# Keys of two batches at once in rounded products of 240 columns, values in rounded products, first operands in the room of late combine weights

## The edit

From batch 2 on, the keys of one duo are projected for two batches together, out of `ctxT_h` and `ctxT_l` of both, in three rounded products of 240 columns for each pair of heads; batches 0 and 1 keep their fp32 products. `k_t` grows to hold two batches. Values from batch 1 on are projected by three rounded products of 512 columns in place of one fp32 product. High and low parts of the context, Wk and Wv are made by GpSimd, ScalarE and VectorE within the first steps. Key and value chunks have a new order over the steps: in three of them a key chunk and a value chunk fall together, in others there is neither. Wk, the context and Wv now lie where the combine weights of batches 4 to 7 are put later; Wv shares the rows of `mu_nt`. The expert weights lie in the attention's memory and are loaded when the last query product is done. In the head, the loads have another order, both gate scales come by the ScalarE queue, the first activation table is loaded ahead of the wait for them, the first value chunk comes after the first scores, and TensorE's products without use (on `ident`) are spread over the wait.

```diff
-        combT_h = sb(top, "combT_h", [P, B, EC, N], F32R)
-        combT_l = sb(top, "combT_l", [P, B, EC, N], F32R)
+        combT_h0 = sb(top, "combT_h0", [P, B // 2, EC, N], F32R)
+        combT_l0 = sb(top, "combT_l0", [P, B // 2, EC, N], F32R)
...
-        w1_t = sb(top, "w1_t", [P, E, DC, H])
-        w2_t = sb(top, "w2_t", [P, EP, D])
...
+        with ExitStack() as early:
+            wk = sb(early, "wk", [P, INNER])
+            ctx_all = sb(early, "ctx_all", [M, B, KV])
+            mu_nt = sb(early, "mu_nt", [P, 5, ES])
+            wv = mu_nt[:, :, :].rearrange("p r e -> p (r e)")[:, 0:INNER]
...
+        combT_h1 = sb(top, "combT_h1", [P, B // 2, EC, N], F32R)
+        combT_l1 = sb(top, "combT_l1", [P, B // 2, EC, N], F32R)
...
-            wk = sb(attention, "wk", [P, INNER])
-            wv = sb(attention, "wv", [P, INNER])
-            ctx_all = sb(attention, "ctx_all", [M, B, KV])
+            wk_h = sb(attention, "wk_h", [P, INNER], F32R)
+            wk_l = sb(attention, "wk_l", [P, INNER], F32R)
+            wv_h = sb(attention, "wv_h", [P, INNER], F32R)
+            wv_l = sb(attention, "wv_l", [P, INNER], F32R)
             ctxT = sb(attention, "ctxT", [P, B, M])
+            ctxT_h = sb(attention, "ctxT_h", [P, B, M], F32R)
+            ctxT_l = sb(attention, "ctxT_l", [P, B, M], F32R)
...
-            k_t = sb(attention, "k_t", [P, 2, 4, M])
+            k_t = sb(attention, "k_t", [P, DUOS, 2, 2, M])
...
+            w1_t = sb(experts, "w1_t", [P, E, DC, H])
+            w2_t = sb(experts, "w2_t", [P, EP, D])
...
-        def k_chunk(i):
-            c = (i + 3) // 2
-            return c if i % 2 == 1 and 0 <= c < ND // 2 else None
+        KEYS = [(b, (2 * j, 2 * j + 1)) for b in range(2) for j in range(2)]
+        KEYS += [(b, (d,)) for b in range(2, B, 2) for d in range(DUOS)]
+        def k_part(i):
+            if i < 5:
+                return (i + 3) // 2 if i in (-1, 1, 3) else None
+            b, d = divmod(i + 3, DUOS)
+            return KEYS.index((b, (d,))) if b % 2 == 0 and b < B else None
+        def k_needed(i):
+            b, d = divmod(i, DUOS)
+            return KEYS.index((b, (d - d % 2, d - d % 2 + 1)) if b < 2 else (b - b % 2, (d,))) + 1
         def v_chunk(i):
-            c = (i + 2) // 2
-            return c if i % 2 == 0 and 0 <= c < ND // 2 else None
+            if i < 4:
+                return (i + 2) // 2 if i % 2 == 0 else None
+            q, d = divmod(i, DUOS)
+            if d == 0:
+                return 2 * q + q % 2
+            return 2 * q + d - 1 if q % 2 == 0 and d >= 2 else None
...
             sp.dma_start(x_all[:, 0, :, :], rows(x[0, :, :], P)).then_inc(x0_loaded, 16)
+            sp.dma_start(ctx_all[:, 0, :], ctx_kv[0, :, :]).then_inc(ctx0_loaded, 16)
             sp.dma_start(wk[:, 0:INNER // 2], Wk[:, 0:INNER // 2]).then_inc(wk0_loaded, 16)
             sp.dma_start(wq_raw[:, :, WQ[1]], rows(Wq, P)[:, :, WQ[1]]).then_inc(wq_loaded[1], 16)
-            sp.dma_start(wv[:, :], Wv).then_inc(wv_loaded, 16)
             sp.dma_start(wq_raw[:, :, WQ[2]], rows(Wq, P)[:, :, WQ[2]]).then_inc(wq_loaded[2], 16)
+            sp.dma_start(x_all[:, 1, :, :], rows(x[1, :, :], P)).then_inc(x1_loaded, 16)
             sp.dma_start(wk[:, INNER // 2:INNER], Wk[:, INNER // 2:INNER]).then_inc(wk_loaded, 16)
-            sp.dma_start(x_all[:, 1, :, :], rows(x[1, :, :], P)).then_inc(x1_loaded, 16)
+            sp.dma_start(wv, Wv).then_inc(wv_loaded, 16)
             sp.dma_start(ctx_all[:, 1:B, :], ctx_kv[1:B, :, :].rearrange("b m k -> m b k")).then_inc(ctx_loaded, 16)
-            sp.dma_start(x_all[:, 2:B, :, :], x[2:B, :, :].rearrange("b (t p) d -> p b t d", p=P)).then_inc(x_loaded, 16)
             sp.dma_start(wo_raw, rows(Wo, P)).then_inc(wo_loaded, 16)
             sp.dma_start(mu_raw[:, :, :], mu.rearrange("(c p) e s -> p c (e s)", p=P)).then_inc(mu_loaded, 16)
-            sp.wait_ge(mul_ready, 1)
+            sp.dma_start(x_all[:, 2:B, :, :], x[2:B, :, :].rearrange("b (t p) d -> p b t d", p=P)).then_inc(x_loaded, 16)
+            sp.wait_ge(q_done, ND)
             sp.dma_start(w1_t[:, :, :, :], w1.rearrange("e (c p) h -> p e c h", p=P)).then_inc(exp_loaded, 16)
...
-            pool.dma_start(gates[:, 0:1], g_xattn.partition_broadcast(P)).then_inc(gate0_loaded, 16)
...
+            def ctxT_halves(j):
+                first, last = CTX[j]
+                pool.wait_ge(ctxT_ready, j + 1)
+                nc.gpsimd.tensor_copy(ctxT_h[:, first:last, :], ctxT[:, first:last, :]).then_inc(ctxTh_ready, 1)
+                pool.wait_ge(ctxTh_ready, j)
+                nc.gpsimd.tensor_tensor(ctxT_l[:, first:last, :], ctxT[:, first:last, :], ctxT_h[:, first:last, :].bitcast(F32),
+                                        ALU.subtract).then_inc(ctxTl_ready, 1)
+            def wk_low():
+                pool.wait_ge(wkh_ready, 1)
+                nc.gpsimd.tensor_tensor(wk_l[:, :], wk[:, :], wk_h[:, :].bitcast(F32), ALU.subtract).then_inc(wkl_ready, 1)
...
-                if i == -1:
-                    wo_low(0)
+                if 0 <= i < 4:
+                    wo_low(i)
+                if i == 0:
                     mu_square()
-                if 0 <= i < 3:
-                    wo_low(i + 1)
+                if i == 1 or i == 2:
+                    ctxT_halves(i)
                 if i == 3:
                     mu_unit()
+                if i == 4:
+                    wk_low()
...
+            act.dma_start(gates[:, 0:1], g_xattn.partition_broadcast(P)).then_inc(gates_loaded, 16)
             act.dma_start(gates[:, 1:2], g_ffn.partition_broadcast(P)).then_inc(gates_loaded, 16)
-            act.dma_start(ctx_all[:, 0, :], ctx_kv[0, :, :]).then_inc(ctx0_loaded, 16)
             act.dma_start(wq_raw[:, :, WQ[0]], rows(Wq, P)[:, :, WQ[0]]).then_inc(wq_loaded[0], 16)
...
+            def wv_high():
+                act.wait_ge(wv_loaded, 16)
+                copy(wv_h[:, :], wv).then_inc(wvh_ready, 1)
+            def wk_high():
+                act.wait_ge(wk_loaded, 16)
+                copy(wk_h[:, :], wk[:, :]).then_inc(wkh_ready, 1)
+            def k_copy(n):
+                b, duos = KEYS[n]
+                act.wait_ge(k_done, n + 1)
+                if b < 2:
+                    copy(k_t[:, duos[0]:duos[1] + 1, :, b, :],
+                         (y_ps if n == 0 else proj_ps)[:, 0:4 * M].rearrange("p (e u m) -> p e u m", e=2, u=2)).then_inc(k_ready, 1)
+                else:
+                    act.wait_ge(scores_done, DUOS * (b - 1) + duos[0] + 1)
+                    copy(k_t[:, duos[0], :, :, :].rearrange("p u b m -> p (u b m)"), proj_ps[:, 0:4 * M]).then_inc(k_ready, 1)
...
-            act.wait_ge(gates_loaded, 16)
-            act.wait_ge(gate0_loaded, 16)
+            nc.scalar.preload_act_table_set("exp_and_others")
+            act.wait_ge(gates_loaded, 32)
             nc.scalar.activation(tanhs[:, :], gates[:, :], ACT.Tanh).then_inc(tanh_ready, 1)
             nc.scalar.preload_act_table_set("natural_log_exp_and_others")
             guess1(0)
...
             k_copy(0)
             wq_high(1)
             wq_high(2)
-            v_copy(0)
...
+                if k_part(i) is not None and v_chunk(i) is not None:
+                    k_copy(k_part(i))
...
-                if i == -1:
-                    ctxT_copy(1)
-                    wo_high(0)
                 if i == 0:
                     ctxT_copy(2)
-                if 0 <= i < 3:
-                    wo_high(i + 1)
+                    wv_high()
+                if 0 <= i < 4:
+                    wo_high(i)
+                if i == 3:
+                    wk_high()
...
-                if k_chunk(i) is not None:
-                    k_copy(k_chunk(i))
+                if k_part(i) is not None and v_chunk(i) is None:
+                    k_copy(k_part(i))
+                if i == -1:
+                    v_copy(0)
+                    ctxT_copy(1)
...
+            def wv_low():
+                dve.wait_ge(wvh_ready, 1)
+                split(wv_l[:, :], wv, wv_h[:, :]).then_inc(wvl_ready, 1)
...
+                    wv_low()
                     dve.wait_ge(munorm_done, 1)
+                    dve.wait_ge(wvl_ready, 1)
+                    dve.wait_ge(v_done, 2)
...
-            def project_k(c):
+            def project_k(n):
+                b, duos = KEYS[n]
+                pe.wait_ge(ctxT_ready, ctx_group(b) + 1)
+                if b < 2:
+                    for k in range(4):
+                        w = slice((2 * duos[0] + k) * P, (2 * duos[0] + k + 1) * P)
+                        last = nc.tensor.matmul((y_ps if n == 0 else proj_ps)[:, k * M:(k + 1) * M], wk[:, w], ctxT[:, b, :],
+                                                start=True, stop=True)
+                else:
+                    pe.wait_ge(wkl_ready, 1)
+                    pe.wait_ge(ctxTl_ready, ctx_group(b + 1))
+                    for u in range(2):
```

(87 more changed lines are left out.)

## The computation

```python
qh = (layernorm(x) @ Wq)          # (8, 256, 256) @ (256, 1024), 16 heads of 64
kh = (ctx_512 @ Wk)               # (8, 120, 128) @ (128, 1024)
vh = (ctx_512 @ Wv)               # (8, 120, 128) @ (128, 1024)
attn = softmax(einsum('bhnd,bhmd->bhnm', qh, kh) / 8)
x = x + tanh(g_xattn) * (einsum('bhnm,bhmd->bhnd', attn, vh) @ Wo + bo)
...
# soft mixture of experts: 16 experts, 16 slots each, hidden size 64
logits = einsum('bnd,des->bnes', l2norm(xn) * scale, l2norm(mu))
slot_in = einsum('bnd,bnes->besd', xn, softmax(logits, over tokens))
slot_out = gelu(slot_in @ w1 + b1) @ w2 + b2
x = x + tanh(g_ffn) * einsum('besd,bnes->bnd', slot_out, softmax(logits, over slots))
```

## Where the time went without the edit

| what | value |
|---|---|
| time, median of 3 | 326.43 us (326.42 to 327.28) |
| the profiled execution | 325.91 us, its span 323.1 us |
| granted TensorE clock, mean | 0.992 of full speed |
| TensorE busy | 308.8 us, 96% of the span |
| ScalarE busy | 242.2 us, 75% |
| VectorE busy | 206.6 us, 64% |
| GpSimd busy | 122.1 us, 38% |
| variance of the first batch ready on VectorE | 5.9 us after the span's start |
| DMA of the first columns of Wq, from the ScalarE queue | issued at 1.98 us, landed 5.5 us later |
| DMA of the expert weights w1 and w2, 1024 KB each | 11.0 us from issue to landing |
| start of the last query product, of the first expert product | 247.59 us, 270.28 us |

### One profiled run, no edit

The page is one execution under the profiler, slowest core; times in us unless marked ns, Lnnn a source line. Parts: engine busy times, 40 slices in busy tenths (PEclk is TensorE's granted clock), DMA queues, the critical chain, the costliest instruction groups (busy, mean ns, idle before and its releaser), DMA issues.

```text
span 323.1 us, 7774 instructions
## 1 busy us (share of the span) xinstructions
PE 308.8 (96%) x2771; PEld 267.1 (83%) x2771; DVE 206.6 (64%) x525; ACT 242.2 (75%) x890; POOL 122.1 (38%) x123
## 2 busy tenths in 40 slices
PE   7689999999999999999999999999999998988985
PEld 7668888798988898889888988898889886877975
DVE  1364458876697749874987498749743962586242
ACT  0759697896988788878896889688968885847441
POOL 1178354243624342434244424442444243102333
PEclk9889999999999999999999999999999999999999
DMA  6980000190000000000000000000000000000123
GB/s 203 311 281 2 3 0 3 35 226 4 0 3 3 1 2 1 2 2 0 4 0 2 3 0 2 0 3 1 2 2 1 2 0 2 2 2 2 34 97 130
DMA packets 10371, 11.09 MB, mean 34 GB/s; under 512 B 678, under 2 KB 9598, under 8 KB 10334
## 3 DMA queue, kind: packets, MB, share of 16 engines
q1 hardware_dynamic: 9511, 9.87, 10.5%
q0 software_dynamic: 272, 0.42, 0.4%
q10 hardware_dynamic: 551, 0.32, 0.3%
HBM read 8.51 MB, written 2.10 MB: 33 GB/s over the span
## 4 chain that ended last, share of the span: by engine, by line
PE 82%; ACT 8%; DVE 4%; issue 3%; DMA 2%; POOL 1%; ACTq 0%; POOLq 0%
PE y_ps L934 14%; PE proj_ps L934 13%; PE scores_ps L1002 10%; PE probT_ps L1013 9%; PE attn_ps L1024 9%; PE misc_a L934 6%; PE proj_ps L982 4%; PE proj_ps L989 4%; PE scores_ps L934 3%; ACT prob L420 3%; DMA gates<-in_g_xattn_dram 2%; PE misc_b L1073 2%; PE misc_b L1081 1%; PE misc_a L944 1%; PE proj_ps L1132 1%
## 5 line engine op out<-in xcount | busy, mean ns | idle before, releaser
L300 POOL TENSOR_TENSOR prob<-prob,prob_rec 128x480 f32<-128x480 f32 x64 | 64.1, 1010 | 138.2 <-DVE prob_rec L708 138.2
L420 ACT ACTIVATE prob<-scores_ps,neg_max 128x120 f32<-128x120 f32 x256 | 88.1, 377 | 2.1 <-DVE neg_max L697 2.1
L420 ACT ACTIVATION_READ_ACCUMULATOR prob<-scores_ps,neg_max 128x1 f32 x256 | 57.5, 225 | 0.0
L697 DVE TENSOR_REDUCE neg_max<-scores_ps 128x8 f32<-128x960 f32 x32 | 36.9, 1153 | 18.8 <-PE scores_ps L1002 18.6
L1002 PEld LDWEIGHTS scores_ps<-k_t,q_t 64*128 64x128 f32 x512 | 31.1, 187 | 11.8 <-issue 9.8
L934 PE MATMUL proj_ps<-xT_h,wq_h 128*128 128x256 f32 x128 | 39.4, 308 | 1.5 <-DVE xT_l L641 1.5
L380 ACT ACTIVATE probT<-probT_ps 120x512 f32<-120x512 f32 x64 | 38.3, 599 | 3.1 <-PE probT_ps L1013 3.1
L380 ACT ACTIVATE attn_h<-attn_ps 128x512 fp32r<-128x512 f32 x32 | 19.1, 597 | 28.1 <-PE attn_ps L1024 28.1
L1013 PE MATMUL probT_ps<-ident,prob 128*120 128x128 f32 x256 | 39.8, 278 | 0.0
L1002 PE MATMUL scores_ps<-k_t,q_t 64*128 64x120 f32 x512 | 37.0, 284 | 0.7 <-ACT prob L420 0.7
L934 PE MATMUL y_ps<-wo_h,attn_h 128*128 128x256 f32 x128 | 36.5, 285 | 1.2 <-DVE attn_l L641 1.0
(11 more groups left out here) (204 smaller groups left out, 718.6 us busy)
## 6 DMA issues: line engine op xcount, KB each, us to landing
out_dram<-out_t SPq DMA_DIRECT2D x7, 256.0 KB, 2.1
x_all<-in_x_dram SPq DMA_DIRECT2D x1, 1536.0 KB, 13.2
slot_in<-in_L_xattn_Wo_dram SPq DMA_DIRECT2D x1, 1024.0 KB, 15.6
w_t<-in_L_ffn_w_dram SPq DMA_DIRECT2D x1, 1024.0 KB, 11.0
x_all<-in_x_dram SPq DMA_DIRECT2D x2, 256.0 KB, 5.9
wk<-in_L_xattn_Wk_dram SPq DMA_DIRECT2D x2, 256.0 KB, 6.1
wv<-in_L_xattn_Wv_dram SPq DMA_DIRECT2D x1, 512.0 KB, 6.6
slot_in<-in_L_xattn_Wq_dram SPq DMA_DIRECT2D x1, 512.0 KB, 7.4
```

Of the source, the lines that this page charges most:

```text
L300: nc.gpsimd.tensor_tensor(pr, pr, prob_rec[:, i % 2, u, :, :].unsqueeze(3).broadcast_to([P, 2, NT, M]), ALU.mult).then_inc(prob_ready, 1)
L420: last = nc.scalar.activation(prob[:, i % 2, u, h, t, :], scores_ps[:, h, j:j + M], ACT.Exp, bias=neg_max[:, i % 2, h, u, t:t + 1], accum_ ...
L697: V.tensor_reduce(neg_max[:, i % 2, :, :, :].rearrange("p h u t -> p h (u t)"), scores_ps[:, :, 0:4 * M].rearrange("p h (j m) -> p h j m", ...
```

## Timing with the edit

The edit saved 0.73% of the run time.

The changed kernel takes 324.04 us (median of 13 runs, 321.94 to 325.05) against 326.57 us for the kernel before beside it (13 runs): ratio 0.9927, 95% interval 0.9906 to 0.9948. It is 2.5 us faster (1.7 to 3.1 by the interval); 319.8 was forecast. Its profiled execution took 324.04 us with a span of 322.0 us, against 323.1 before.

A forecast was written before the change was run, and what follows sets the result against it. The prediction took TensorE to bound the kernel where keys and values are projected, and a chain through ScalarE the head. From 326.4 us it took 4.5 (chunks) and 4 (head), added 1.9 (losses): 319.8 us, range 316.0 to 323.3.

The forecast's parts named there:

- what is lost again behind the head: First steps: 1 to 1.5 us of the head's gain lost again, through load floor, ScalarE's Wv copies and low halves.
- time taken from TensorE where keys and values are projected is taken from the end: Key and value projection: TensorE is busy 96% of the span, waits run over it without a gap, so savings reach the end.
- the bunching of chunks: Steps where K and V fall together: costs some 0.5 us.
- a key chunk saves 0.18 us and a value chunk 0.17 us: Key and value projection: rounded products save 12 x 0.18 + 14 x 0.17 = 4.5 us together.
- The rival: Key chunks: rounded products narrower than 256 columns run at the fp32 rate, 18 us more, time 340 us; slower given 0.10.
- 4 us at the first scores: Head: gates landing at about 5, first guess near 6.5 and first value product moved bring first scores 4 us earlier.
- the late load of the expert weights: After the last query product: some 20 us for a transfer of 11, so it stays off the path.
- The sum's total: Whole kernel: 326.4 - 4.5 - 4 + 1.9 = 319.8 us.

## Afterwards

### Why the prediction was wrong

The main cause: as built, the rounded keys and values cost more in waits than they save on TensorE. With keys and values back in fp32 and only the new head and the new loads kept, the kernel took 321.17 us; the whole change takes 324.04 us (326.57 before). The largest piece is a stall of VectorE behind GpSimd. GpSimd's subtraction for the low half of Wk (1024 columns, 2.37 us) holds a VectorE instruction of 128x2 elements that takes 0.17 us otherwise, for 2.39 us. TensorE then stands still for 2.47 us ahead of the output projection, and one step takes 11.39 us instead of 7.63. Cut into four parts of 0.73 us over four steps, the same subtraction leaves that step at 8.17 us and the kernel at 321.38 us. Done twice in place, it makes the step 14.00 us and the kernel 326.23 us, 1.5 to 2.2 us over the change, and stalls VectorE a second time, on an instruction pair that takes 2.59 us instead of 0.87.

Step by step:

- The forecast put what is lost again behind the head at 1 to 1.5 us, with the low halves of VectorE and GpSimd named in that term. This term failed most: it was 2.06 us up to step 6, and then 3.76 us at once in the stall above. It named the low halves only as more work for two engines and never asked which VectorE instructions run beside GpSimd's. Of the 2.06 us, 1.43 are lost with fp32 keys and values too; there a low half of Wo, moved to a later step, runs beside a VectorE instruction that takes 1.38 us instead of 0.42. ScalarE's copy of Wv (0.95 us, 1.2 forecast) lies on the chain in full.
- It said that time taken from TensorE where keys and values are projected is taken from the end, because TensorE is busy 96% of the span and the chain runs over it, and put 0.5 us on the bunching of chunks. This step failed too. It is true for a step that keeps its chunk. A step without one is 0.66 us shorter than a step with a rounded chunk, and then VectorE's queue, which was hidden just behind TensorE, comes out: the attention output's low half is late, and the next step is 0.6 us longer than with one chunk in each step (8.72 us against 8.12). This comes three times and makes up 1.8 of the 2.1 us that are missing: 2.11 us of the 4.2 arrived.
- It said that a key chunk saves 0.18 us and a value chunk 0.17 us, with 240 columns costing at most what 256 do. Right: a product of 240 columns occupies 0.114 us, one of 512 columns 0.23 to 0.24. With one chunk in each step from 9 to 24, the stretch from step 7 to step 31 gave 4.2 us, where the same prices say 4.0. The rival, that rounded products under 256 columns run at the fp32 rate, is refuted by the 0.114 us. (Its price was low by its own rule: four times 0.119 x 240/256 is 0.45 us and not 0.4, a chunk 2.7 us.)
- It said 4 us at the first scores, from the gates on ScalarE's queue, one table load ahead of the wait, and the value product put later. The measured 4.84 us (5.1 to 5.5 in the other profiles) look like a hit, but the parts differ. The gates landed at 5.6, not 5, and the first guess ran at 7.15 instead of 6.5 (the sum's own 1.7 + 3.7 us, the tanh's 0.2 and one table load already give 6.9), so the first query product started 3.3 us earlier. Moving the value product gave only 0.3 us, since the query copy now stands in its place. The other 1.2 us were in no sum: the first query product ran at full clock, 1.68 us instead of 2.90. TensorE was idle for 0.16 us ahead of it, where it had been for 1.46; that this is why the clock stayed up was not tried by itself. Without that piece the head gave 3.6 us.
- It said that the late load of the expert weights is off the path. Right: the load runs in two slices of the page, at 21 and 241 GB/s, and no wait on it stands among those of TensorE.

In the profile the change is 1.13 us ahead of the kernel before at the scores of step 31, where the forecast had 6.6 us; the stall's 3.76 us is over two thirds of what is missing. Of it, about 1.6 us are the clock: with the later chunks in another order and everything up to here unchanged, the standstill was the same (2.46 us), but the granted clock stayed at 1.00 and the step took 9.80 us instead of 11.39. That holds for the profiled executions; the change's runs with a mean clock of 1.000 took 323.99 and 321.94 us, so the clock's share of the median is open.

On the stall, the Trainium skill, "SBUF — State Buffer", section "SBUF: two separate sides", states that VectorE and GpSimd share a pair of ports which is "an exclusive lock", held for the whole instruction by whichever starts first, against VectorE instructions in a 2-port mode or with two inputs in SBUF. Two held durations agree with it, 2.39 us beside 2.37 and 0.75 beside 0.73, and the pair of 2.59 us ended 0.7 us after the GpSimd instruction beside it. Which mode the 128x2 instruction runs in, no run here shows.

The kernel before already had such a hold, so it could have been seen in its trace. Timelines of VectorE and of GpSimd in the kernel before:

```profile
98.25 1.04 DVE L749 TENSOR_SCALAR nt<-nt 128x2 f32<-128x2 f32 x1 [1.05 <-ACT squares L443]
```

```profile
98.00 1.26 POOL L313 TENSOR_TENSOR xn_l<-xn,xn_h 128x512 fp32r<-128x512 f32 x1
```

The same VectorE instruction takes 0.17 us at 67.65, ahead of GpSimd's `xn_l`. There the hold stayed hidden behind TensorE. In the changed kernel this same instruction, at 1.04 to 1.06 us, stands in the chain of waits in all three steps behind one without a chunk, so part of the second loss may be GpSimd's too; no run took it away.

With both losses removed (four parts, one chunk in each step) the kernel took 319.17 us, 0.6 us under the forecast (its ratio of 0.9796 would be 319.9). The sum's total was right for a kernel in which its parts do not collide, but partly by errors that cancel: there the head gave 5.5 us at the first scores instead of 4, and 2.6 us were lost up to step 7 instead of 1 to 1.5.

### What to carry to other kernels

- Work that is given to GpSimd because it is little busy is not free: its elementwise instructions on SBUF can stop VectorE for their whole length. Before placing a long one, look at what VectorE does at that moment and who waits for it, and search the profile that you have for tiny VectorE instructions that take as long as GpSimd's beside them; if the work can't go elsewhere, cut it, since in four parts over four steps it cost 0.5 us in the step where the whole had cost 3.76, and nothing that can be seen in the later ones.
- When TensorE is busy nearly throughout, savings must be spread evenly over the steps. A step made shorter than the second engine's queue passes nothing on; the same number of products in another order was worth 2.1 us here.
- When a change has parts, the time of one part alone is the control: here one part gave more than the whole.

### What the runs showed that was not expected

- The clock after a standstill is not determined by its length alone. TensorE stood still 2.47 us in the changed kernel's profile and 2.46 us in that with one chunk in each step, ahead of the same products. In the first the granted clock was 0.76 between 63 and 66 us and 0.67 between 66 and 69 us (at 1.2 GHz for part of it), in the second 1.00 throughout. The second started its standstill 0.3 us earlier in the span; whether that is the reason was not tried. With the subtraction done twice the standstill was 4.2 us, and the clock 0.50 from 63 to 69 us.
- Not every VectorE instruction is held. Beside the second subtraction, one that reads one operand from an accumulator and had started 0.14 us earlier took its usual 0.68 us, and the next one, with its large operands in SBUF, took 2.59 us.
